# An oriented pooling gate and a Fourier block on eight cores: the filler matmuls of the second half left out

## The chip, the cores and the metric

The kernel runs on the eight NeuronCores of one Trainium2 chip. Each core takes one of the eight images and runs the same program; the cores exchange nothing. The time is device microseconds of the slowest core. A core has TensorE (matmuls, PE in the profile, with its weight loads as PEld), VectorE (DVE), ScalarE (ACT), GpSimd (POOL) and SyncE (SP), which here only starts DMAs. The engines run their own instruction streams and meet at semaphores.

## What is computed

The input is 8 images of 64 by 64 pixels with 16 channels in float32. Two blocks follow each other.

The first block makes an angle per pixel out of two small convolutions, sums nine bilinear samples along that direction and nine across it, mixes both through two 1x1 convolutions and multiplies the image by the two sigmoid gates. The second block is the one that this change touches:

```
h  = pointwise(layernorm(x, g1, b1), w_te)
F  = fft2(h)
fc = gelu(pointwise([real F, imag F], w_fc))
sp = real(ifft2(fc))
x1 = x + pointwise(sp, w_tp)
h2 = pointwise(layernorm(x1, g2, b2), w_fe)
return x1 + pointwise(gelu(depthwise3x3(h2, w_dw) + b_dw), w_fp)
```

Both layer norms are over the 16 channels of a pixel.

## The kernel before

One core holds its whole image in on-chip memory and works through a fixed order that is written out by hand for each engine. Transforms are matmuls with constant matrices. In the first half (up to 46 us) TensorE turns images into the bilinear samples and folds the products together. The second half goes through these stages on TensorE:

- **Norm 0**, the first layer norm. VectorE forms channel sums `st`, one matmul with `half_mean` adds the two halves of the channels and spreads the mean (`channel_sums(0, 1)`), VectorE centres, ScalarE squares, VectorE sums, a second matmul spreads the variance (`square_sums(0)`), and VectorE and ScalarE form the reciprocal root and scale the result into `zq` (a slice of `kept` in the trace).
- **Y and F**, the two directions of the forward transform (16 and 32 matmuls), then eight transposes (FT, line 1055), the mixing matmuls (G), a Gelu on ScalarE, and the projection Z, from which copies of VectorE and ScalarE go to the array `Z` (a slice of `prod`).
- **P and o**, the two directions of the inverse transform.
- **Norm 1**, the same steps for `x1`, with two sums matmuls; between them TensorE adds `x1` into the banks of the output (32 matmuls).
- The transposes of `z2`, the depthwise 3x3 as matmuls with `cw`, the Gelu, the last projection and the output.

TensorE's stream also holds matmuls whose result nobody reads: `keep_clock(n)` (line 862) issues n products of a 128x128 tile of zeros, `clock_zeros`, with itself. They wait for nothing themselves and stand ahead of a wait. How many there are is set by constants: `KEEP_START`, `KEEP_TURN`, `KEEP_NEAR` and `KEEP_PART` for the first half and the mixing of the gates, `KEEP_NORM` for the three places in each layer norm (ahead of the sums matmul, ahead of the squares matmul, ahead of the transform that takes the result), and `KEEP_Z` for the place between Z and P. Each such product stands in the trace as two records of MATMUL and two of LDWEIGHTS.

All matmuls go through the one-line helper `mm` of line 860, so line 860 in a row names no place; the names of the tiles do.

Of the kernel before, what the change touches and what calls it, by code (L numbers as in the profile page):

```python
# [55 lines left out]


PIECES = [(6, 0, 8, 0), (7, 0, 4, 1), (4, 4, 4, 1)]
KEEP_Z = 5
KEEP_START, KEEP_TURN, KEEP_NEAR, KEEP_PART, KEEP_NORM = 10, 4, 1, (2, 1), ((8, 6, 8), (4, 2, 6))  # L60

CHANNEL_OF = [CH * h + 2 * q + c for q in range(4) for h in range(2) for c in range(2)]

# [183 lines left out]
def oriented_mixer(nc, win_in, img_in, zeros_in, edges_in, front_in, place_in, turn_in, late_in, masks_in, spec_in, out,  # L247
                   front_at, place_at, turn_at, late_at, masks_at, spec_at):
    with ExitStack() as ctx:
# [5 lines left out]
        def S(name):  # L255
            if name not in sems:
                sems[name] = ctx.enter_context(nc.semaphore(name))
            return sems[name]
# [600 lines left out]
        def _(pe):  # L859
            mm = lambda o, l, rhs, start=True, stop=True: pe.matmul(o, l, rhs, start=start, stop=stop, skip_group_check=True)  # L860

            def keep_clock(n, unused=bank[1]):

                for _ in range(n):
                    mm(unused[:, 0:P], clock_zeros[:, :], clock_zeros[:, :])
# [214 lines left out]

            keep_clock(KEEP_Z)
            pe.wait_ge(S("Z_sb"), 6)
# [76 lines left out]
```

## Time and profile before

| | |
|---|---|
| median of 3 runs | 90.73 us (90.62 to 90.78) |
| the profiled execution | 90.93 us |
| span of its slowest core, core 2 | 89.1 us |
| spans of the eight cores | 87.9 to 89.1 us |
| busy: TensorE / weight loads / VectorE / ScalarE / GpSimd | 81.7 / 55.4 / 47.5 / 37.4 / 29.2 us |

The span runs from a core's first to its last instruction; the rest of the profiled execution's time, 1.8 us, lies around it. The granted clock is the share of its full speed (2.4 GHz) at which TensorE was allowed to run; 0.50 is its lower level, 1.2 GHz. A row of the timeline gives the start, the time from the first to the last end of the merged instructions, the engine, the line, the operation with its tiles, and in brackets the idle time ahead of it and who ended that.

### The profile page before, as it was taken

The page shows a single profiled execution, that of the slowest core. Times are in us where ns is not written, and L with a number is a line of the kernel's source. Part 1 is how long each engine was busy: PE and PEld are TensorE (multiplying, and loading weights), DVE is VectorE, ACT ScalarE, POOL GpSimd, SP SyncE. Part 2 cuts the span into 40 slices and gives each one's busy share as a digit, 9 for nine tenths or more (in the row PEclk, how much of TensorE's full clock was granted, in tenths as well). Part 3 has the DMA queues.
Part 4 walks back from the last instruction along what each step waited for, and adds up shares of the span by engine and source line. Part 5 has one row for each costly group of instructions (what it writes and reads, how often), then busy time and mean ns, then how long its engine had stood idle before and what let it go on. Part 6 is the DMA issues. An engine that isn't in the chain of part 4 may idle for free.

```text
span 89.1 us, 2118 instructions; the slowest of 8 cores (87.9 to 89.1 us)
## 1 busy us (share of the span) xinstructions
PE 81.7 (92%) x882; PEld 55.4 (62%) x882; DVE 47.5 (53%) x120; ACT 37.4 (42%) x78; POOL 29.2 (33%) x52
## 2 busy tenths in 40 slices
PE   5998999999999999999997899879999999899950
PEld 5964975535545423336766799744999898845410
DVE  0000686999999999950118664640282864530320
ACT  4102238495899005010348362647432735523130
POOL 7400089979982989338302300000000000000000
PEclk9999999999999999999999999999999999999999
DMA  1989700220000000000000000000000000000022
GB/s 29 245 211 277 244 26 6 40 56 0 0 4 7 0 0 7 0 0 7 0 0 0 0 0 7 0 0 0 7 0 0 0 7 0 0 7 0 0 59 59
DMA packets 2286, 2.91 MB, mean 33 GB/s; under 512 B 1168, under 2 KB 1424, under 8 KB 2276
## 3 DMA queue, kind: packets, MB, share of 16 engines
q1 hardware_dynamic: 2132, 2.68, 11.9%
q8 instruction: 7, 0.11, 0.5%
q10 hardware_dynamic: 144, 0.09, 0.4%
q14 instruction: 3, 0.02, 0.1%
HBM read 2.49 MB, written 0.28 MB: 31 GB/s over the span
## 4 chain that ended last, share of the span: by engine, by line
PE 83%; DVE 8%; ACT 3%; issue 2%; ACTq 0%
PE bank L860 82%; DVE st L810 1%; DVE x L791 1%; DVE st L794 1%; PE bank L1055 1%; DVE kept L820 1%; ACT prod L604 1%; ACT prod L520 1%; ACT st L615 1%; ACT hid L528 1%; DVE st L816 1%; DVE st L817 1%; DVE st L818 1%; DVE st L813 1%; ACT prod L641 1%
## 5 line engine op out<-in xcount | busy, mean ns | idle before, releaser
L860 PE MATMUL bank<-clock_zeros 128*128 128x128 f32 x114 | 17.8, 310 | 1.0 <-DVE clock_zeros L653 1.0
L860 PEld LDWEIGHTS bank<-clock_zeros 128*128 128x128 f32 x114 | 15.7, 216 | 2.5 <-issue 1.2
L860 PE MATMUL bank<-near_diff,turn_c 64*64 64x512 f32 x60 | 16.6, 594 | 0.0
L860 PE MATMUL bank<-near_sum,turn_c 64*64 64x512 f32 x60 | 16.6, 594 | 0.0
L860 PEld LDWEIGHTS bank<-near_sum,turn_c 64*64 64x64 f32 x60 | 6.4, 132 | 6.5 <-issue 4.8
L860 PE MATMUL bank<-prod,place_c 128*64 128x512 f32 x40 | 9.2, 600 | 0.0
L767 DVE TENSOR_TENSOR prod<-kept,bank 128x512 f32<-128x512 f32 x12 | 7.8, 678 | 0.0
L520 ACT ACTIVATE prod<-bank 128x256 f32<-128x256 f32 (+1 forms) x10 | 4.3, 428 | 7.8 <-PE bank L860 6.9
L860 PE MATMUL bank<-near_sum,place_c 64*64 64x512 f32 x16 | 7.4, 602 | 0.1
L520 ACT ACTIVATE kept<-bank 128x512 f32<-128x512 f32 x12 | 6.8, 594 | 1.4 <-PE bank L860 1.4
L860 PE MATMUL bank<-projp,turn_c 64*64 64x512 f32 x16 | 7.3, 605 | 0.0
L860 PE MATMUL bank<-spec_c,prod 128*64 128x64 f32 (+1 forms) x224 | 7.1, 222 | 0.2 <-DVE prod L368 0.2
L860 PEld LDWEIGHTS bank<-spec_c,prod 128*64 128x64 f32 (+1 forms) x224 | 6.6, 129 | 0.4 <-ACT prod L520 0.3
L860 PEld LDWEIGHTS bank<-near_diff,turn_c 64*64 64x64 f32 x60 | 6.5, 132 | 0.0
L860 PE MATMUL bank<-zT,cw 112*128 112x256 f32 (+1 forms) x18 | 5.7, 459 | 0.1
L860 PEld LDWEIGHTS bank<-prod,place_c 128*64 128x64 f32 x40 | 2.6, 136 | 4.9 <-issue 4.0
L860 PEld LDWEIGHTS bank<-zT,cw 112*128 112x128 f32 x18 | 3.2, 189 | 2.6 <-issue 2.4
L379 DVE COPY prod<-bank 64x256 f32<-64x256 f32 x6 | 2.5, 420 | 4.3 <-PE bank L860 4.2
L860 PEld LDWEIGHTS bank<-late_w,prod 128*128 128x128 f32 x32 | 3.6, 192 | 0.8 <-ACT prod L626 0.8
L767 DVE TENSOR_TENSOR prod<-bank,weights 128x512 f32<-128x512 f32 x6 | 4.1, 682 | 0.0
L444 POOL TENSOR_TENSOR near_sum<-projp 128x512 f32<-128x512 f32 x1 | 1.3, 1262 | 8.3 <-ACT projp L520 8.3
L441 POOL TENSOR_TENSOR near_diff<-projp 128x512 f32<-128x512 f32 x3 | 3.8, 1275 | 0.0
(166 smaller groups left out, 134.3 us busy)
## 6 DMA issues: line engine op xcount, KB each, us to landing
late_w<-in_late SPq DMA_DIRECT2D x1, 720.0 KB, 6.9
spec_c<-in_spec SPq DMA_DIRECT2D x1, 416.0 KB, 6.7
win<-in_win SPq DMA_DIRECT2D x2, 198.0 KB, 3.4
turn_c<-in_turn SPq DMA_DIRECT2D x1, 256.0 KB, 5.5
img<-in_img SPq DMA_DIRECT2D x1, 256.0 KB, 6.2
out<-prod SPq DMA_DIRECT2D x2, 128.0 KB, 2.3
border<-border_scratch SPq DMA_DIRECT2D x2, 72.0 KB, 2.8
front_w<-in_front ACTq DMA_DIRECT2D x1, 89.0 KB, 3.5
```

The source lines that it names most:

```text
L379: return copy(dst, Z_ps[q][64 * kxh:64 * kxh + 64, :].rearrange("p (n r c i) -> p n r c i", n=8, r=2, i=2)[:, :, ri])
L441: pl.tensor_tensor(near_diff[:, n - 1, :], shifted(n), shifted(-n), ALU.subtract).then_inc(S("far_added"), 1)
L444: pl.tensor_tensor(near_sum[:, 0, :], shifted(1), shifted(-1), ALU.add).then_inc(S("next_added"), 1)
L520: copy = lambda dst, src, **kw: act.activation(dst, src, ACT.Copy, **kw)
L528: act.activation(hid[:, :, :].rearrange("p j y -> p (j y)"), conv_ps, ACT.Relu, bias=K("b3")).then_inc(S("hid_sb"), 1)
L604: act.activation(tg[:, 32 * h:32 * h + 32, :, :].rearrange("p x s c -> p (x s c)"), gate_ps[h][:, :], ACT.Tanh, scale=0.5).then_inc(S("tg_ ...
L615: act.activation(st[:, 4, :], st[:, 3, :], ACT.Abs_reciprocal_sqrt).then_inc(S(f"ln{i}_root"), 1)
L641: act.activation(yout[64:P, 256:512], f_late[64:P, 256:512], ACT.Identity, bias=K("b_fp")[64:P, :]).then_inc(S("y_sb1"), 1)
L767: v.tensor_tensor(pixels(prod[:, 1 + s, :]), pixels(turned), by_channel(weight), ALU.mult).then_inc(S("prod_made"), 1)
L791: v.scalar_tensor_tensor(out=x2[:, half, :], in0=sq[:, half, :], scalar=0.5, in1=img[:, half, :], op0=ALU.mult, op1=ALU.mult).then_inc(S(" ...
L794: ins = v.tensor_reduce(st[:, 0, half], x2[:, half, :], AX_X, ALU.add)
L860: mm = lambda o, l, rhs, start=True, stop=True: pe.matmul(o, l, rhs, start=start, stop=stop, skip_group_check=True)
```

## The change

The six counts of `KEEP_NORM` and the count `KEEP_Z` become zero. That takes 22 products out of norm 0, 12 out of norm 1 and 5 from the place ahead of P: 39 products, 78 of the 114 records on `clock_zeros`. The filler of the first half and of the gate mixing stays. Nothing else is edited.

```diff
-KEEP_Z = 5
-KEEP_START, KEEP_TURN, KEEP_NEAR, KEEP_PART, KEEP_NORM = 10, 4, 1, (2, 1), ((8, 6, 8), (4, 2, 6))
+KEEP_Z = 0
+KEEP_START, KEEP_TURN, KEEP_NEAR, KEEP_PART, KEEP_NORM = 10, 4, 1, (2, 1), ((0, 0, 0), (0, 0, 0))
```

TensorE's order at norm 0, between the gate matmuls (`late_w,rT`) and the Y matmuls (`spec_c,kept`); `st,spec_c` are the sums and the squares matmul:

```order
 L860 MATMUL bank<-late_w,rT 64x256 x8
-L860 MATMUL bank<-clock_zeros 128x128 x8
-L860 MATMUL bank<-st,spec_c 128x64
-L860 MATMUL bank<-clock_zeros 128x128 x6
-L860 MATMUL bank<-st,spec_c 128x64
-L860 MATMUL bank<-clock_zeros 128x128 x8
+L860 MATMUL bank<-st,spec_c 128x64 x2
 L860 MATMUL bank<-spec_c,kept 64x128 x16
```

The two norm matmuls are all that is left on TensorE between the gates and Y; both still wait for VectorE.

TensorE's order from Z (`late_w,prod`) over P and o (both `spec_c,prod 64x64`) to norm 1 and the transposes of `z2` (`spec_c,z`); `spec_c,prod 32x64` are the 32 matmuls that add `x1` to the output's banks:

```order
 L860 MATMUL bank<-late_w,prod 128x64 x16
-L860 MATMUL bank<-clock_zeros 128x128 x5
 L860 MATMUL bank<-spec_c,prod 64x64 x48
-L860 MATMUL bank<-clock_zeros 128x128 x4
 L860 MATMUL bank<-st,spec_c 128x64 x2
 L860 MATMUL bank<-spec_c,prod 32x64 x32
-L860 MATMUL bank<-clock_zeros 128x128 x2
 L860 MATMUL bank<-st,spec_c 128x64
-L860 MATMUL bank<-clock_zeros 128x128 x6
 L860 MATMUL bank<-spec_c,z 48x64 x32
```

The real matmuls keep their order; P now follows Z directly, and the squares matmul follows the `x1` matmuls directly. The streams of the other engines are the same in both kernels.

## Rows read from the trace of the kernel before

**Rows 1.** The page: granted clock in 40 slices; shares of the chain that ended last.

```profile
PEclk9999999999999999999999999999999999999999
...
PE 83%; DVE 8%; ACT 3%; issue 2%; ACTq 0%
```

**Rows 2.** The timeline of core 2 from the gates to Y.

```profile
46.48 2.05 PE L860 MATMUL bank<-clock_zeros 128*128 128x128 f32 x16
...
49.03 0.44 PE L860 MATMUL bank<-st,spec_c 128*128 128x64 f32 x2 [0.50 <-DVE st L794]
...
50.41 0.75 DVE L810 TENSOR_REDUCE st<-kept 128x32 f32<-128x256 f32 x2
51.22 0.30 PEld L860 LDWEIGHTS bank<-st,spec_c 128*128 128x128 f32 x2 [0.55 <-DVE st L810]
51.22 0.43 PE L860 MATMUL bank<-st,spec_c 128*128 128x64 f32 x2 [0.36 <-DVE st L810]
...
51.49 2.00 PE L860 MATMUL bank<-clock_zeros 128*128 128x128 f32 x16
51.69 0.23 DVE L813 TENSOR_SCALAR st<-bank 128x64 f32<-128x64 f32 x1 [0.53 <-PE bank L860]
...
53.69 0.33 PE L860 MATMUL bank<-spec_c,kept 128*64 128x128 f32 x2 [0.19 <-DVE kept L820]
```

**Rows 3.** The timeline of core 2 from Z to the first P matmuls.

```profile
61.95 3.79 PE L860 MATMUL bank<-late_w,prod 128*128 128x64 f32 x32
63.99 2.68 DVE L379 COPY prod<-bank 64x256 f32<-64x256 f32 x6 [4.16 <-PE bank L860]
...
66.84 0.57 PE L860 MATMUL bank<-spec_c,prod 128*64 128x64 f32 x12
```

**Rows 4.** The timeline of core 2 through norm 1.

```profile
70.75 0.42 DVE L844 TENSOR_REDUCE st<-prod 128x64 f32<-128x256 f32 x1
...
71.15 0.56 PE L860 MATMUL bank<-st,spec_c 128*128 128x64 f32 x4
71.64 1.63 PEld L860 LDWEIGHTS bank<-spec_c,prod 64*32 64x32 f32 x64
71.64 1.79 PE L860 MATMUL bank<-spec_c,prod 64*32 64x64 f32 x64
71.81 0.76 DVE L805 SCALAR_TENSOR_TENSOR kept<-bank,prod 128x256 f32<-128x256 f32 x2 [0.64 <-PE bank L860]
...
72.72 0.75 DVE L810 TENSOR_REDUCE st<-kept 128x32 f32<-128x256 f32 x2 [0.15 <-ACT kept L612]
...
73.36 0.71 PE L860 MATMUL bank<-clock_zeros 128*128 128x128 f32 x4
...
74.28 0.23 DVE L813 TENSOR_SCALAR st<-bank 128x64 f32<-128x64 f32 x1 [0.80 <-PE bank L860]
...
76.09 0.32 PE L860 MATMUL bank<-spec_c,z 64*48 64x64 f32 x4 [0.46 <-DVE z L820]
```

**Rows 5.** Core 5: its last matmuls, and a window behind them (granted clock is third from last).

```profile
83.42 1.19 PE L860 MATMUL bank<-prod,late_w 128*64 128x256 f32 x4
...
86.00:87.00 1.00, 0.00 (x0) 0.00 (x0) 0.00 (x0) 0.00 (x0) 0.00 (x0) 0.68 0.55 127
```

**Rows 6.** Core 2: its last matmuls, and a window behind them.

```profile
84.68 1.19 PE L860 MATMUL bank<-prod,late_w 128*64 128x256 f32 x4
...
89.00:90.00 1.00, 0.00 (x0) 0.00 (x0) 0.00 (x0) 0.00 (x0) 0.00 (x0) 0.52 0.00 0
```

**Rows 7.** TensorE's timeline at the start, core 2.

```profile
1.04 4.63 PE L860 MATMUL bank<-clock_zeros 128*128 128x128 f32 x20 [1.04 <-DVE clock_zeros L653]
5.60 2.22 PE L860 MATMUL bank<-win,front_w 96*32 96x256 f32 x24
```

**Rows 8.** TensorE's timeline at the start, core 5.

```profile
1.04 4.11 PE L860 MATMUL bank<-clock_zeros 128*128 128x128 f32 x20 [1.04 <-DVE clock_zeros L653]
5.08 1.51 PE L860 MATMUL bank<-win,front_w 96*32 96x256 f32 x24
```

**Rows 9.** Span and mean granted clock of these two cores.

```profile
core 2: 89.1 us, clock 1.000
...
core 5: 87.9 us, clock 0.991
```

## The prediction

> **What bounds the kernel now.** I read the page first. The chain of work that ended last is TensorE for 83% of the span, and the granted clock stands at full speed, 2.4 GHz, in all 40 slices [rows 1]. So the end is set by TensorE working at its upper level, with short stretches in which it waits for VectorE. Those stretches are the two layer norms, and there I read the timeline. In norm 0 the gates end at about 46.5 us, filler runs, the sums matmul starts at 49.03 after a wait for VectorE of 0.50, the squares matmul at 51.22 after 0.36, and Y at 53.69 after 0.19 [rows 2]. The reader is to see that each time TensorE is done with the filler before VectorE is done with its sum: here the filler is not on the path. In norm 1 it is different: the brackets name TensorE as what VectorE waited for, 0.64 and 0.80 us, where norm 0 has 0.53 for the same step [rows 2, 4].
>
> The second thing to read is what TensorE's clock does where no filler stands. The kernel has two such places, its start and its end. They need a word of care: the rows give 1.00 from the first microsecond, but the 20 filler records at the start take 4.63 us on core 2, 0.231 each, and 16 of them take 2.00 us in norm 0, 0.125 each [rows 2, 7]. The start is at the lower level, and the granted clock is only recorded from its first change on. I read the level at the start from durations.
>
> **What the change takes off the path, at full clock.** It removes 78 records on TensorE, 44 of them in norm 0, and no instruction of another engine.
>
> Norm 0: nothing. All three groups end before what TensorE then waits for (0.50, 0.36 and 0.19 us of idle time) [rows 2]. VectorE's and ScalarE's chain hides them.
>
> Ahead of P: VectorE's last copy of Z ends at 63.99 + 2.68 = 66.67, P starts at 66.84 [rows 3]. A start behind a wait for VectorE comes 0.06 us after it (50.41 + 0.75 = 51.16, matmul at 51.22) [rows 2]. Without filler P starts at 66.73: 0.11 us saved.
>
> Norm 1, sums: VectorE's second sum ends at 70.75 + 0.42 = 71.17, and VectorE goes on at 71.81, 0.64 later; norm 0 needs 0.53 from 51.16 to 51.69 for the same handover. That saves 0.11 us. Norm 1, squares: VectorE's sum ends at 72.72 + 0.75 = 73.47 and VectorE goes on at 74.28, which is 0.81, against 0.53: 0.28 us saved, if the 64 records of `x1` don't stand in the way. They end at 71.64 + 1.79 = 73.43, and start earlier by the 0.11 as well, so they don't [rows 2, 4]. The filler ahead of the `z2` transposes ends before VectorE, which TensorE awaits for 0.46 us: nothing.
>
> The sum at full clock is 0.11 + 0.11 + 0.28 = 0.50 us saved.
>
> **What the clock does then.** Behind the last matmul of the kernel the granted clock falls to its lower level, 1.2 GHz, on every core where the trace reaches far enough. On core 5 the last matmul ends at 83.42 + 1.19 = 84.61, and the window 86 to 87 has a mean of 0.68, so the fall is at 86 + (0.68 - 0.50) / 0.50 = 86.36, which is 1.75 us after it [rows 5]. On core 2 the matmuls end at 85.87 and the window 89 to 90 has 0.52: the fall is at 89.04, 3.17 us later [rows 6]. So a fall comes 1.75 to 3.17 us after TensorE goes quiet, differently on each core.
>
> In norm 0 TensorE has, once the filler is gone, two pairs of records of 0.44 and 0.43 us between 46.5 and 53.69 us [rows 2]. That is 7.2 us with 0.87 us of work, over twice the longest of those delays. I take it that the clock falls there on all eight cores. The other reading, that the two pairs hold the level up, is a rival below. Between Z and P the quiet time is 65.74 to 66.73, about 1.0 us, less than 1.75: no fall. In norm 1 it runs from about 74.0 (the squares matmul then starts near 73.5 and ends 0.4 later) to 76.09, 2.1 us, within the bounds: a fall on some cores, just before or after TensorE takes up its work again.
>
> The way back up is read at the start. All cores begin to work TensorE at 1.04 us. On core 5 the 20 filler records are through at 5.08. With 0.231 each before the rise and 0.125 each after it, (t - 1.04) / 0.231 + (5.08 - t) / 0.125 = 20 gives t = 4.40: the rise came 3.4 us after the work began [rows 7, 8]. On core 2 all 20 are slow, and the 24 convolution records behind them take 2.22 us against 1.51 on core 5. The ratio of the two levels is 0.231 / 0.125 = 1.85, so a microsecond of work at the lower level loses 1 - 1 / 1.85 = 0.46 us. The 0.71 us lost mean 1.55 us at the lower level: a rise near 5.60 + 1.55 = 7.15, 6.1 us after the work began. The reading can be tested: 2.7 us more at the lower level should cost 2.7 x 0.46 = 1.24 us, and the two spans are 89.1 and 87.9 us [rows 9].
>
> **The price.** Y and F are work of TensorE without a break, and so is what follows norm 1, so the lower level is paid in full there. From 53.69 the clock needs 3.4 to 6.1 us to come back, which costs 3.4 x 0.46 = 1.56 to 6.1 x 0.46 = 2.81 us. I take the middle, 2.2: the slowest core's own late start is already in the 89.1 us, and the delay of the second rise need not be the longest on the same core. In norm 1 a core whose clock falls around 76 pays at least 1.56 us in the transposes and the convolution; one whose clock stays up pays 0. I take 1.56, since the slowest of eight cores sets the time and only one of the slow ones has to fall. The norm matmuls that meet the lower level (the squares matmul of norm 0 surely) have their latency on the path. The trace has none of them at that level; their 0.43 us would be 0.80 by the ratio, 0.37 more, and 0 is the other bound; I take 0.2.
>
> The sum: 90.93 - 0.50 + 0.2 + 2.2 + 1.56 = 94.39 us for the profiled execution. That one lies 0.2 over the median of the runs, so 94.2 us.
>
> The Trainium skill speaks against this change too: "TensorE: Matmul & The Clock Gate", section "HAM oscillation — how this bites in real kernels", tells of a kernel whose bursts of matmuls with waits between them each start at half speed again. The tails of cores 2 and 5 agree as far as the fall goes; the return of a burst after a fall in the middle of a kernel stands in no row here.
>
> **The rivals.**
>
> The clock falls in norm 0 alone, and norm 1 is too short on all the cores that count. For it: its 2.1 us of quiet are less than core 2's 3.17. Against it: they are more than core 5's 1.75. The time is 94.2 - 1.56 = 92.6 us.
>
> The rise takes longer than at the start. There TensorE had nothing but filler and one convolution; F consists of 64-column matmuls, and FT and G have short waits for copies between them. Should the rise miss its first occasion, the lower level lasts beyond F, some 3 us more (the difference of the two rises seen is 2.7), at 0.46: 1.3 to 1.6 us more, about 95.7 us; a second miss in the convolution gives 97.
>
> No fall at all, the other side. The place that decides is norm 0: if two short pairs of matmuls in 7.2 us hold the upper level, norm 1, which has more work in less time, does as well. Then only the 0.50 us is left: 90.73 - 0.50 = 90.2 us. For it: no single quiet stretch would be longer than from 46.5 to 49.03, 2.5 us, and core 2 stayed up for 3.17. Against it: core 5 fell after 1.75, and one slow core is enough. It decides the sign from the point at which less than 0.50 / 0.46 = 1.1 us of work is done at the lower level.
>
> By the table of the same page, section "Why this matters for your kernels", what is to be avoided is single long gaps between bursts of matmuls. Counted so, none of the gaps here need be long enough, and the time would be that 90.2 us; the fall of core 5 is the row that speaks against it.
>
> A fall that just pays for the saving, low for about 1.1 us on the slowest core, leaves the time where it was.
>
> **How the numbers follow.** I give both falls 0.48, norm 0 alone 0.22, a later rise 0.17, no fall 0.09, and a fall that only balances the saving 0.04. The likeliest gives 94.2 us; with the bounds of the norm 0 price (0.6 either way) and of the norm matmuls (0.2) its own range is 93.4 to 95.0. Reaching to norm 0 alone, with the same bound below it, and to one later rise gives 92.0 to 96.2, which leaves out the no-fall cases and the second miss. A change of 0.2%, 0.18 us, is about what a measurement of this kernel can tell from none. Faster is the no-fall case, 0.09; the same, 0.04; slower, the remaining 0.87.
>
> **What the changed profile would show.** Granted clock: 0.50 somewhere between 48 and 51 us on every core, and up again between 57 and 60 us. Y's 32 records, which now follow each other at full clock from 53.69 on, nearly twice as slow. A second stretch at 0.50 around 76 to 81 us on some cores, among them the slowest. P directly behind VectorE's last copy, and VectorE's waits in norm 1 at 0.53 where the clock is up. Spans that spread more between the cores than the 1.2 us now. I would be wrong if the clock row stays at 1.00 through Y, or if a stretch at 0.50 lasts well past FT.

## The result, and the profile after

The changed kernel takes 95.63 us in the median of 4 runs (95.16 to 95.73), the kernel before 90.75. The ratio is 1.0528, 95% interval 1.049 to 1.0565: slower by 5.3%. The forecast was 94.2 with a range of 92.0 to 96.2, so the range holds the time, but the likeliest case's own range, 93.4 to 95.0, does not. Some executions of any of these kernels are slower as a whole, or on one die at a lower clock; the ratios, and the medians given from here on, leave them out.

The profiled execution took 95.16 us, 4.23 more than that of before. Its page, with the lines that answer to [rows 1]:

```profile
span 93.4 us, 1963 instructions; the slowest of 8 cores (90.7 to 93.4 us)
...
PE 77.6 (83%) x804; PEld 51.9 (56%) x804; DVE 47.5 (51%) x120; ACT 37.4 (40%) x78; POOL 29.2 (31%) x52
...
PEclk9999999999999999999985555999975999589998
...
PE 78%; DVE 13%; ACT 4%; issue 2%; DVEq 0%; ACTq 0%
```

TensorE has 78 records fewer and is less busy, the other engines are as busy as before, and the kernel is longer. The clock row has three dips while TensorE works (the 8 at its end comes behind the last matmul), where before it had none. Spans and mean clocks of the slowest core and of a typical one:

```profile
core 2: 93.4 us, clock 0.905
...
core 4: 92.0 us, clock 0.943
```

In each of the four runs one or two cores have a mean clock of 0.903 to 0.905, and among them is the slowest; the others lie between 0.938 and 0.945. Where the dips of core 2 begin and end is read from windows of two microseconds (the granted clock is third from last):

```profile
48.00:50.00 2.00, 0.25 (x2) 0.19 (x2) 1.51 (x4) 0.75 (x2) 0.26 (x1) 0.58 0.00 0
...
58.00:60.00 2.00, 1.22 (x33) 1.11 (x30) 1.12 (x2) 1.15 (x2) 0.00 (x0) 0.86 0.00 0
68.00:70.00 2.00, 1.61 (x36) 1.61 (x38) 0.34 (x1) 0.23 (x1) 0.00 (x0) 0.70 0.04 8
72.00:74.00 2.00, 1.51 (x30) 1.23 (x28) 1.56 (x5) 1.69 (x3) 0.00 (x0) 0.95 0.00 0
...
78.00:80.00 2.00, 1.13 (x24) 1.13 (x26) 1.07 (x4) 1.07 (x2) 0.00 (x0) 0.76 0.00 0
...
82.00:84.00 2.00, 2.00 (x12) 1.09 (x9) 0.69 (x1) 0.59 (x1) 0.00 (x0) 0.89 0.00 0
```

A mean of 0.58 from 48 to 50 is a fall at 48 + 2 x (0.58 - 0.50) / 0.50 = 48.3. In the same way the clock is up at 58.6, falls at 68.8, is up at 72.2, falls at 79.0 and is up at 82.4. Core 4 has only the first and the last dip:

```profile
50.00:52.00 2.00, 0.69 (x2) 0.50 (x2) 0.97 (x3) 0.51 (x3) 0.00 (x0) 0.67 0.00 0
56.00:58.00 2.00, 2.00 (x38) 2.00 (x37) 0.45 (x2) 0.38 (x1) 0.00 (x0) 0.62 0.00 0
...
68.00:70.00 2.00, 1.50 (x50) 1.50 (x52) 0.72 (x2) 0.64 (x2) 0.00 (x0) 1.00 0.03 8
...
78.00:80.00 2.00, 2.00 (x46) 2.00 (x42) 0.69 (x1) 0.59 (x1) 0.00 (x0) 0.50 0.00 0
```

It fell at 50.7, was up at 57.5, and stayed up from 68 to 70. Now the stages of core 2, whose starts answer to those in [rows 2 to 4]:

```profile
47.65 0.41 PE L860 MATMUL bank<-st,spec_c 128*128 128x64 f32 x2 [2.57 <-DVE st L794]
...
49.81 0.69 PE L860 MATMUL bank<-st,spec_c 128*128 128x64 f32 x2 [1.75 <-DVE st L810]
50.54 0.23 DVE L813 TENSOR_SCALAR st<-bank 128x64 f32<-128x64 f32 x1 [0.78 <-PE bank L860]
...
52.52 3.68 PE L860 MATMUL bank<-spec_c,kept 128*64 128x128 f32 x32 [2.02 <-DVE kept L820]
...
65.79 1.61 PE L860 MATMUL bank<-late_w,prod 128*128 128x64 f32 x13
...
68.39 4.68 PE L860 MATMUL bank<-spec_c,prod 128*64 128x64 f32 x96 [0.99 <-DVE prod L379]
...
74.87 0.76 DVE L805 SCALAR_TENSOR_TENSOR kept<-bank,prod 128x256 f32<-128x256 f32 x2 [0.60 <-PE bank L860]
...
77.06 0.23 DVE L813 TENSOR_SCALAR st<-bank 128x64 f32<-128x64 f32 x1 [0.53 <-PE bank L860]
...
78.87 3.54 PE L860 MATMUL bank<-spec_c,z 64*48 64x64 f32 x64 [1.85 <-DVE z L820]
```

TensorE is quiet for up to 2.57 us at a time, then Y's 32 records take 3.68 us. Four of these starts cut the span into five stretches. Core 2 before and core 2 after:

| from | to | before | after | difference |
|---|---|---|---|---|
| start of the span | sums matmul of norm 0 | 49.03 | 47.65 | -1.38 |
| sums matmul | Y | 4.66 | 4.87 | +0.21 |
| Y | P | 13.15 | 15.87 | +2.72 |
| P | transposes of z2 | 9.25 | 10.48 | +1.23 |
| transposes | end of the span | 13.0 | 14.5 | +1.5 |

They add up to +4.3, the difference of the spans, 93.4 and 89.1 us. The same four starts on core 4 after the change:

```profile
48.72 0.41 PE L860 MATMUL bank<-st,spec_c 128*128 128x64 f32 x2 [2.57 <-DVE st L794]
...
53.58 0.70 PE L860 MATMUL bank<-spec_c,kept 128*64 128x128 f32 x4 [2.02 <-DVE kept L820]
...
68.50 2.55 PE L860 MATMUL bank<-spec_c,prod 128*64 128x64 f32 x80 [0.99 <-DVE prod L379]
...
77.43 1.80 PE L860 MATMUL bank<-spec_c,z 64*48 64x64 f32 x38 [1.85 <-DVE z L820]
```

There Y to P is 14.92, 1.77 more than core 2 had before, and P to the transposes 8.93, 0.32 less: that stretch ran at full clock.

### The profile page after: what moved, and what is told of

The parts are those of the page before. It is cut to its first block, busy times and chain, and to the rows that moved or that the text cites. A ratio compares the mean times of both kernels' runs of the same rounds, so it can differ in the third digit from the quotient of the medians.

```text
span 93.4 us, 1963 instructions; the slowest of 8 cores (90.7 to 93.4 us)
## 1 busy us (share of the span) xinstructions
PE 77.6 (83%) x804; PEld 51.9 (56%) x804; DVE 47.5 (51%) x120; ACT 37.4 (40%) x78; POOL 29.2 (31%) x52
## 4 chain that ended last, share of the span: by engine, by line
PE 78%; DVE 13%; ACT 4%; issue 2%; DVEq 0%; ACTq 0%
PE bank L860 77%; DVE prod L379 3%; DVE st L810 2%; DVE kept L805 1%; ACT kept L612 1%; DVE st L844 1%; DVE prod L842 1%; DVE x L791 1%; DVE st L794 1%; PE bank L1055 1%; DVE kept L820 1%; ACT prod L520 1%; ACT prod L604 1%; ACT st L615 1%; ACT hid L528 1%
## 5 line engine op out<-in xcount | busy, mean ns | idle before, releaser
L860 PE MATMUL bank<-spec_c,prod 128*64 128x64 f32 (+1 forms) x224 | 9.7, 266 | 1.0 <-DVE prod L379 1.0
L860 PEld LDWEIGHTS bank<-spec_c,prod 128*64 128x64 f32 (+1 forms) x224 | 9.4, 174 | 1.2 <-DVE prod L379 1.1
L860 PE MATMUL bank<-clock_zeros 128*128 128x128 f32 x36 | 6.7, 341 | 1.0 <-DVE clock_zeros L653 1.0
L860 PEld LDWEIGHTS bank<-clock_zeros 128*128 128x128 f32 x36 | 5.8, 243 | 1.9 <-DVE clock_zeros L653 1.0
L860 PE MATMUL bank<-st,spec_c 128*128 128x64 f32 x10 | 2.4, 326 | 5.2 <-DVE st L794 2.6
L860 PE MATMUL bank<-spec_c,kept 128*64 128x128 f32 x32 | 3.7, 420 | 2.0 <-DVE kept L820 2.0
L860 PEld LDWEIGHTS bank<-st,spec_c 128*128 128x128 f32 x10 | 1.7, 212 | 6.2 <-issue 3.0
L860 PE MATMUL bank<-spec_c,z 64*48 64x64 f32 x64 | 3.5, 303 | 1.9 <-DVE z L820 1.9
```

## The experiments

The first four each give up, or put back, one part.

**Filler ahead of P put back.**

```diff
-KEEP_Z = 0
+KEEP_Z = 5
```

> The five products ahead of P are put back, both norms stay without filler. Theory A (the clock falls at three separate places, and ahead of P on about one core of eight): no core falls between Z and P, no core keeps three low stretches or a mean clock near 0.905, all lie near 0.94; 95.6 - 1.4 = 94.2 us, with 93.8 to 94.5 as bounds. Rival B (the third low stretch of the slowest core is a late result of norm 0, and the products ahead of P only delay P by 0.1): one core still has a mean clock near 0.905, 95.6 to 95.8 us.

Measured: 94.44 us in the median of three runs, ratio to the kernel before 1.0387 (1.0325 to 1.0449). The core with the longest span, which is also the one with the lowest clock, is

```profile
core 1: 92.8 us, clock 0.926
```

No core has three dips and none is near 0.905; seven of the eight cores still dip twice. Theory A has the time, within its bounds and 0.2 above its value, but not all of the clock: core 1 lies at 0.926 and not near 0.94, because its first dip is a long one, from 48.8 to 59.0 us. Rival B falls: the third dip goes with the filler ahead of P, which is worth about 1.3 us here (1.0528 against 1.0387).

**Filler ahead of P alone left out**, both norms as before.

```diff
-KEEP_Z = 5
+KEEP_Z = 0
```

> Only the five products ahead of P are left out, both norms keep their filler. Theory A: on about one core of eight the clock falls as P begins, at a cost of 1.3 to 1.5 us on that core; all others gain 0.1. The slowest core is 1.2 us slower at most if it is that one: 91.0 to 92.0 us. Rival B: no core falls, 0.1 is saved, 90.6 us.

Measured: 91.04 us, 1.0026 (0.9989 to 1.0062), not to be told from no change. Theory A's time just holds it, and the clock decides: in the profile cores 0 and 3 have a mean of 0.981, and in eight of the ten executions at least one core has 0.979 to 0.981. Core 0, Z and P on TensorE's timeline, then the window of its fall:

```profile
60.65 3.79 PE L860 MATMUL bank<-late_w,prod 128*128 128x64 f32 x32
65.42 2.88 PE L860 MATMUL bank<-spec_c,prod 128*64 128x64 f32 x54 [0.99 <-DVE prod L379]
```

```profile
65.00:66.00 1.00, 0.58 (x16) 0.89 0.00 0
```

And P on core 1, which stayed up:

```profile
66.76 1.44 PE L860 MATMUL bank<-spec_c,prod 128*64 128x64 f32 x42 [0.99 <-DVE prod L379]
```

Core 0 falls at 65.78, 1.34 us after its last Z matmul (64.44), though the wait ahead of P is 0.99 us on both. So the fall does happen here alone. In this execution it costs the kernel next to nothing because of which core it hits: core 0 begins P 1.34 us ahead of core 1, and ends at 89.2 us, where core 1 has 89.0. In the three longest of the ten, 91.42 to 91.65 us, a core with such a clock is the slowest, at 89.6 to 89.9 us.

**Norm 0 alone.**

```diff
-... ((8, 6, 8), (4, 2, 6))
+... ((0, 0, 0), (4, 2, 6))
```

> Only norm 0 loses its 22 products. Theory A: every core falls between 48 and 51 us and is up again between 55 and 59 us; Y and F take 1.85 times as long meanwhile; 1.5 to 2.9 us more, near 93.0 us. Rival C (the missing products matter by what they do to the order of TensorE and not by the clock): norm 0 has the filler off the path, so 90.7 us and a clock of 1.00 throughout.

Measured: 93.38 us, 1.0304 (1.0231 to 1.0376). All eight cores fall; their mean clocks are 0.944 or 0.962 to 0.963, and the profile's slowest core is one of the two at 0.944, with Y as slow as in the changed kernel:

```profile
54.03 3.68 PE L860 MATMUL bank<-spec_c,kept 128*64 128x128 f32 x32 [2.02 <-DVE kept L820]
```

Theory A, and rival C is out: leaving out filler that was on no path costs 3.0%.

**Norm 1 alone.**

```diff
-... ((8, 6, 8), (4, 2, 6))
+... ((8, 6, 8), (0, 0, 0))
```

> Only norm 1 loses its 12 products. Theory A: 0.39 us saved on the path, a fall near the start of the transposes on most cores, which costs 1.5 us there; 91.7 us, with 90.4 if no slow core falls. Rival C: 0.39 saved and a clock of 1.00: 90.35 us.

Measured: 91.36 us, 1.0060 (1.0025 to 1.0094). That lies between Theory A's two times and rules rival C out, but "most cores" was wrong: only one of the eight dips in the profile, between none and three in seven other runs, and four in the two longest, of 92.11 and 93.20 us.

```profile
core 2: 89.3 us, clock 0.981
```

By their ratios norm 0, norm 1 and the place ahead of P cost 3.0, 0.6 and 0.3% when left bare one at a time, 3.9 together. The whole change costs 5.3%. They don't add, and that became the second question.

**Only what ended after VectorE cut away.** Three products fewer, or four:

```diff
-KEEP_Z = 5
+KEEP_Z = 4
-... ((8, 6, 8), (4, 2, 6))
+... ((8, 6, 8), (3, 1, 6))
```

> One product fewer at each of the three places where filler ended after VectorE: four ahead of P, three ahead of the sums of norm 1, one ahead of its squares. Theory A (filler is worth its clock, and only what ends after VectorE costs): the clock stays at 1.00 and 0.11 + 0.11 + 0.15 = 0.37 us are saved, 0.996 of the kernel before. Rival D (the counts before are the least that hold the clock): some core falls in norm 1 or ahead of P, 1.003 to 1.01.

Measured: 90.48 us, 0.9962 (0.9931 to 0.9994). With `(3, 0, 6)` for norm 1:

> As the trimmed kernel, and nothing at all ahead of the squares of norm 1. Theory A: 0.50 us saved and the clock at 1.00, 0.9945. Rival D: a fall in norm 1 on some core, 1.003 to 1.01.

Measured: 90.52 us, 0.9966 (0.9945 to 0.9988). Both beat the kernel before by 0.3 to 0.4%, with no core below 0.991 in either profile, so rival D falls; the second is above its forecast of 0.9945 and no faster than the first. In one other run of each, 91.05 and 90.89 us, one core is at 0.981, which the kernel before shows now and then as well. What is saved stands in VectorE's waits, here with `(3, 0, 6)`:

```profile
64.29 2.69 DVE L379 COPY prod<-bank 64x256 f32<-64x256 f32 x6 [4.17 <-PE bank L860]
...
67.03 2.55 PE L860 MATMUL bank<-spec_c,prod 128*64 128x64 f32 x80
...
71.96 0.76 DVE L805 SCALAR_TENSOR_TENSOR kept<-bank,prod 128x256 f32<-128x256 f32 x2 [0.60 <-PE bank L860]
...
74.15 0.22 DVE L813 TENSOR_SCALAR st<-bank 128x64 f32<-128x64 f32 x1 [0.53 <-PE bank L860]
```

P starts 0.05 us after the last copy instead of 0.17, and the waits in norm 1 go from 0.64 to 0.60 and from 0.80 to 0.53 [rows 3, 4].

**Half the filler in norm 0.**

```diff
-... ((8, 6, 8), (4, 2, 6))
+... ((4, 3, 4), (4, 2, 6))
```

> Norm 0 with half of its filler (4, 3 and 4 products instead of 8, 6 and 8), the rest as before; none of it is on the path in either. Theory A, if any filler holds the level: 90.8 us, 1.00 throughout. Theory A, if half leaves too much quiet: falls in norm 0 on all or some cores, 92 to 93.4 us, with Y and F slow meanwhile. Rival C (order, not clock): 90.8 us whatever the clock does.

Measured: 92.92 us, 1.0245 (1.0199 to 1.029). Half is not enough, as Theory A's second form has it, and this run parts clock from order most cleanly, since in one execution some cores fall and some do not. Core 0, then core 2, the same instructions (the clock means are 0.963 and 1.000; two of its other runs, 92.61 and 93.75 us, also have cores near 0.962 and at 1.000 side by side):

```profile
51.47 2.02 PE L860 MATMUL bank<-clock_zeros 128*128 128x128 f32 x8
53.70 3.68 PE L860 MATMUL bank<-spec_c,kept 128*64 128x128 f32 x32 [0.21 <-DVE kept L820]
```

```profile
50.76 1.11 PE L860 MATMUL bank<-clock_zeros 128*128 128x128 f32 x8
52.95 1.97 PE L860 MATMUL bank<-spec_c,kept 128*64 128x128 f32 x32 [1.08 <-DVE kept L820]
```

The same eight filler records take 2.02 or 1.11 us and the same Y 3.68 or 1.97, the price of the level without any difference in the program.

**P delayed.** The changed kernel with twelve products ahead of P instead of none.

```diff
-KEEP_Z = 0
+KEEP_Z = 12
```

> Both norms without filler as in the changed kernel, but twelve products ahead of P: P and everything behind it comes 7 x 0.23 = 1.6 us later than with five. With five, seven of eight cores fell in norm 1, while one to three of eight did where norm 0 kept its filler. Theory E (it is a matter of timing: the slow stretch behind norm 0 brings the cores to norm 1 at a moment at which the fall is due): moved by 1.6 us, clearly fewer cores fall in norm 1, four or fewer, and the time is 94.5 + 1.6 - 0.5 = 95.6 us or less. Rival F (a core that has fallen once falls more easily again): still seven or eight cores with two low stretches, 96.1 us.

Measured: 95.12 us, 1.0454 (1.0405 to 1.0502). No core dips in norm 1, against eight of eight in the changed kernel and seven of eight with five products. Core 0 of this kernel, norm 1 still without filler and with the same wait of 1.85 us, on the timeline and as a window with its granted clock:

```profile
78.98 1.99 PE L860 MATMUL bank<-spec_c,z 64*48 64x64 f32 x64 [1.85 <-DVE z L820]
```

```profile
78.00:80.00 2.00, 1.02 (x36) 1.02 (x38) 1.18 (x4) 1.18 (x2) 0.00 (x0) 1.00 0.00 0
```

This is what Theory E forecast, and more fully than it said; rival F is out, since every core had fallen in norm 0 and none fell again while it had work. Delaying every core by 1.6 us costs only 0.6 more than five products did (1.0454 against 1.0387), because a dip is gone. The seven more products are also 1.6 us of dense work; they end some 7 us before the pause in norm 1 begins, but no run here delays P without them. With five products one core, core 2, already kept its clock through the same pause of 1.85 us.

**Norm 0 and the place ahead of P.**

```diff
-KEEP_Z = 5
-... ((8, 6, 8), (4, 2, 6))
+KEEP_Z = 0
+... ((0, 0, 0), (4, 2, 6))
```

> Norm 0 and the place ahead of P without filler, norm 1 with it. Additive theory: the single effects add, 93.4 + 0.2 = 93.6 us. Compounding theory (the core that stays low longest behind norm 0 is also the one that falls again ahead of P): one core has a mean clock near 0.925 instead of 0.944, and the time is 93.4 + 1.1 = 94.5 us.

Measured: 95.31 and 95.37 us in the two runs behind the ratio, 1.0499 (1.0461 to 1.0538). The two others took 96.93 and 97.05 us, each with one core at 0.910; in the second, which is the profiled one, that core is at its lower level from 10.9 to 21.1 us already, so its rows are not used. In the two behind the ratio the slowest core has a clock of 0.927 and a span of 93.5 or 93.6 us. Compounding, and stronger than the forecast 94.5 us: the place ahead of P, worth 0.2 us alone, is worth 1.8 us behind a norm 0 without filler (1.0499 against 1.0304).

## Why the prediction was right or wrong

**The filler off the path.** Right. TensorE goes quiet for 2.57, 1.75 and 2.02 us where norm 0 had filler, and VectorE's and ScalarE's chain is no shorter for it.

**The saving at full clock**, forecast as 0.11 + 0.11 + 0.28. Measured with `(3, 0, 6)`: 0.12 ahead of P, and P to the transposes takes 8.93 instead of 9.25 us, which is 0.32 for the last two terms. The term for the sums of norm 1 was too big: I took norm 0's handover of 0.53 for it, and it is 0.60 there, so it saves 0.04.

**The fall in norm 0 on all eight cores.** Right in mechanism; every core is at 0.50 in the window from 52 to 54 us, and every mean clock is 0.945 or less. The norm matmuls that meet the lower level cost 0.21, forecast 0.2. The price in Y and F was mis-sized for the core that counts. I took the middle, 2.2, arguing that the second rise need not be longest on the slowest core. It was: on core 2 Y begins at 52.52 and the clock is up at 58.6, 6.1 us later, and Y to P takes 2.72 more, 2.83 with the saving ahead of P added back. That is the upper end of my bounds, 2.81. On core 4 the rise comes after 3.9 us and Y to P takes 1.77 more.

**The slowest core's start.** I also let the late start of the slowest core stand in the sum, since it was in the 89.1 us. The slowest core after the change is one that reached norm 0 early, 1.38 us before the slowest core of the kernel before did. Its lead was lost in the dips. This error took 1.38 us too many into the sum; the price of Y and F and the next step took too few.

**No fall between Z and P.** Wrong, and the step that failed. I held about 1.0 us of quiet against 1.75, the shorter of the two delays behind the last matmul [rows 5, 6]. Core 2 of the changed kernel ends Z at 67.40 and falls at 68.8, core 0 with norms kept falls 1.34 us after Z, and both had taken P up again by then. Two cores' delays were no lower bound (nor an upper one: core 6 of the kernel before still has 1.00 in the window 88 to 89 us, 3.9 us behind its last matmul), and behind the last matmul of a kernel there is silence, while here each fall came just behind one pause among dense work. On core 2 it costs P to the transposes 1.23 more, where core 4 gains 0.32: 1.55 us that my sum has at nothing.

**Norm 1.** A fall on some cores was forecast, at 1.56 us; in the profile it hits all eight and costs core 2 1.5 us. The quiet time is 1.85 us and not 2.1: the forecast left its end, 76.09, unmoved by what is saved ahead of it. That so many cores fall goes with when norm 1 comes, as far as the run with twelve products can show it.

With these the sum closes: -1.38 + 0.21 + 2.72 + 1.23 + 1.5 = 4.3 against the forecast -0.50 + 0.2 + 2.2 + 1.56 = 3.46. That the range held the time is partly luck: Y and F took some 0.6 us more than forecast and P to the transposes 1.6 us more, and the 1.38 us of the start hid most of it.

**The rivals.** "Norm 0 alone", "no fall at all" and a fall that only balances the saving are out. "A later rise" named 95.7 us, very near what was measured, and is out all the same: on core 2 the clock is up at 58.6, before FT, within the delays seen at the start. The count of single long gaps, for which I cited the Trainium skill ("TensorE: Matmul & The Clock Gate", section "Why this matters for your kernels"), does not describe this kernel: the trace disagrees, with falls after pauses of 0.99 us. What the Trainium skill's page "TensorE: Matmul & The Clock Gate" tells in its section "HAM oscillation — how this bites in real kernels", bursts that start again at half speed after waits, is what the dip behind norm 0 shows, Y's 3.68 against 1.97 us.

**Why the parts don't add.** Shown: a pause of the same length brings a dip or not (twelve products ahead of P, which delay it by 1.6 us, take the dip in norm 1 from all cores), and the slow stretch behind norm 0 moves all later pauses. Shown as well: where only the filler ahead of P is gone, the fall in the profile hit two cores that were ahead and then ended level with the rest; with norm 0 bare the slowest core is the one that falls ahead of P too, in the changed kernel by its windows, in the last experiment by its mean clock alone. Not settled: what sets the moments at which a core's clock can fall or rise. No run here varied that by itself, and the way in which it ties one dip to the next is only inferred.

## What to carry to other kernels

Filler that is off the path can still set the time, through the clock of what comes behind it: price a removal by the work done until the clock is back, at about 1.85 times its length here, and do it for the core that is hit worst, not for an average one. A dip moves the next pause, and parts tested one at a time did not add up to the whole. Filler cost time of its own only where it ended after the wait that it fills, and there it could be cut product by product: three or four fewer of the 39 gave 0.3 to 0.4%.

## What the runs showed of the hardware that was not expected

A pause of 0.99 us between dense stretches was enough for a fall on some cores (1.34 and 1.4 us after the last matmul), while others with the same pause stayed at full clock. Filler at half density (eleven products instead of 22 in norm 0) held the upper level on some cores and not on others, in the same execution. And the full filler holds it only nearly: in two runs of the kernel before, 91.63 and 91.64 us, one core had a mean clock of 0.978 or 0.979 and a span of 89.8 us.
